# Context keys and values made one sublayer earlier, with reordered routers, queries and attention ends

## The edit

Keys and values of the context are made by a helper. For sublayers 1, 4 and 10 they are made in the self-attention above (0, 3, 9), for 7 inside as before. The wide cross-attention makes six queries ahead of its first scores and the last two behind them. Gated routers make the logits first, take the exponential on ScalarE, and finish the routing behind expert 0's multiplications. The kernelized attention makes its values without a transpose, masks its projection on VectorE, and takes the norms of keys and queries apart. Self-attention normalises all its tiles before the residuals.

```diff
-TABLES = {2: ACT.Silu, 3: ACT.Exp, 5: ACT.Gelu, 6: ACT.Exp, 8: ACT.Gelu, 9: ACT.Exp, 11: ACT.Silu}
+CONTEXT_BV = {1: "x0_bv", 4: None, 7: "x2_bv", 10: None}
+TABLES = {3: ACT.Exp, 5: ACT.Gelu, 6: ACT.Exp, 8: ACT.Gelu, 9: ACT.Exp}
...
+class Context:
...
+    def keys(self, pe, bank):
+        self.arrive(pe)
+        c, _ = self.pieces["wk"]
+        for j in range(self.nj):
+            ins = pe.matmul(bank(j // 4)[:, j % 4 * SC:(j % 4 + 1) * SC], self.w[:, c + j * P:c + (j + 1) * P], self.core.ctxT[:],
+                            start=True, stop=True)
...
+    def spread(self, pe, bank):
+        pe.wait_ge(self.v_kept, self.nv)
+        for c in range(NSPREAD):
+            ins = pe.matmul(bank(c // 4)[:, c % 4 * P:(c % 4 + 1) * P], self.core.spread[0:SC, c * P:(c + 1) * P],
+                            self.V.rearrange("p h d -> p (h d)"), start=True, stop=True)
+        ins.then_inc(self.v_spread, 1)
...
 # self-attention, TensorE
                         column_scores(s, k)
+                        if s == NSTACK - 1 and k == 1:
+                            context.keys(pe, context_bank)
+                            context.values(pe, 0, context_bank(1))
+                        if s == NSTACK - 1 and k == 4:
+                            context.spread(pe, spread_bank)
...
+                pe.wait_ge(context.k_masked, 2)
+                pe.wait_ge(context.v_ready, 1)
                 for t in range(nq):
                     turn_back(range(NSTACK - 1), t)
 # self-attention, VectorE
+                for half in range(2):
+                    context.mask_keys(dve, half, context_bank)
+                context.place_values(dve, spread_bank)
...
-                for t in range(nq + 1):
-                    if t < nq:
-                        normalise(t)
-                    if t >= 1:
-                        residual(t - 1)
+                for t in range(nq):
+                    normalise(t)
+                for t in range(nq):
+                    residual(t)
 # cross-attention, TensorE
+                if inside:
+                    context.keys(pe, context_bank)
+                    context.values(pe, 0, ps_s[:, 0, :])
+                for j in range(min(NJ, 6)):
                     pe.matmul(bank_q(j), weight("wq", j), xnT[:, 0:nt * P], start=True, stop=True).then_inc(q_made, 1)
...
                         if u < 2:
...
+                            if wide:
+                                for j in range(4 * u, 4 * u + 4):
+                                    query_kept(pe, j)
...
+                        if u == 0 and wide:
+                            for j in (6, 7):
+                                pe.matmul(bank_q(j), weight("wq", j), xnT[:, 0:nt * P], start=True, stop=True).then_inc(q_made, 1)
 # feed-forward
-                        pool.tensor_tensor(e_x[:].rearrange("p t e -> p (t e)"), core.const("euler")[:, 0:NT * E],
-                                           e_x[:].rearrange("p t e -> p (t e)"), ALU.pow).then_inc(ex_ready, 1)
...
+                if gated:
+                    route()
                 for e in range(NE + 1):
...
+                if gated:
+                    act.wait_ge(lx_ready, 1)
+                    act.activation(e_x[:], e_x[:], ACT.Exp).then_inc(ex_ready, 1)
...
                             dve.tensor_tensor(hT[:, e % 2, k, :], act_h[:, i % 2, :], ps_g[:, i % 2, 0:S], ALU.mult).then_inc(hid_ready, 1)
+                        if e == 0:
+                            finish_routing()
 # kernelized attention
-                for h in range(NH):
-                    pool.tensor_scalar(proj[:, h, :], st.piece("proj"), core.const("head8")[:, h:h + 1], 0.0, ALU.mult,
-                                       ALU.add).then_inc(proj_ready, 1)
+                dve.tensor_tensor(proj[:], st.piece("proj").unsqueeze(1).to_broadcast([P, NH, M]),
+                                  core.const("head8").unsqueeze(2).to_broadcast([P, NH, M]), ALU.mult).then_inc(proj_ready, 1)
...
-                pe.wait_ge(qkv_kept, 5)
                 for t in range(NT):
-                    ins = pe.transpose(ps_t[:, t * P:(t + 1) * P], O[:, t, :], ident)
-                ins.then_inc(v_turned, 1)
+                    ins = pe.matmul(ps_k[:, 0, t * P:(t + 1) * P], xnT[:, t * P:(t + 1) * P], st.piece("wv"), start=True, stop=True)
+                ins.then_inc(qkv_made, 1)
...
                     weigh(t)
                     if t + 2 < NT:
                         turn(t + 2)
+                    if t == 0:
+                        context.keys(pe, context_k)
+                    if t in (1, 2):
+                        context.values(pe, t - 1, context_v(t - 1))
...
+                pe.wait_ge(context.v_kept, 2)
...
+                    if t < 2:
+                        context.mask_keys(dve, t, context_k)
```

More of the change, by code:

```diff
@@ L266, in scalar, with __init__, arrive, piece @@
                 act.activation(out, bank(t), ACT.Copy)
+class Context:
+    def __init__(self, st, index):
+        core = st.core
+        self.st, self.core, self.index = st, core, index
+        self.wide = index == WIDE
+        self.dh = 64 if self.wide else 8
+        self.pieces = ATT64 if self.wide else ATT8
+        self.nj = NH * self.dh // P
+        self.n_v = min(BANK, self.nj * P)
+        self.nv = self.nj * P // self.n_v
+        self.w = core.arena[index % 2]
+        at = WIDTHS[index]
+        self.KM = self.w[:, at:at + NH * SC].rearrange("p (h s) -> p h s", h=NH)
+        at += NH * SC
+        self.V = self.w[0:SC, at:at + NH * self.dh].rearrange("p (h d) -> p h d", h=NH)
+        at += NH * self.dh
+        n = 2 * NSPREAD * HALF * (self.dh + 1)
+        self.Vb = None if self.wide else self.w[:, at:at + n].rearrange("p (a c h d) -> p a c h d", a=2, c=NSPREAD, h=HALF)
+        self.k_made, self.k_masked = st.sem("ctx_k_made"), st.sem("ctx_k_masked")
+        self.v_made, self.v_kept = st.sem("ctx_v_made"), st.sem("ctx_v_kept")
+        self.v_spread, self.v_ready = st.sem("ctx_v_spread"), st.sem("ctx_v_ready")
+    def arrive(self, engine):
+        core = self.core
+        engine.wait_ge(core.arrived[self.index % 2], 16 * (core.order.index(self.index) // 2 + 1))
+    def piece(self, name):
+        c, n = self.pieces[name]
+        return self.w[:, c:c + n]
+    def keys(self, pe, bank):
[4 more added lines that the diff above has]
+                            start=True, stop=True)
+            if j % 4 == 3 or j == self.nj - 1:
+                ins.then_inc(self.k_made, 1)
+    def values(self, pe, j, bank):
+        c, _ = self.pieces["wv"]
+        name = CONTEXT_BV[self.index]
+        out = bank[0:SC, 0:self.n_v]
+        ins = pe.matmul(out, self.core.ctxT[:], self.w[:, c + j * self.n_v:c + (j + 1) * self.n_v], start=True, stop=name is None)
+        if name:
+            ins = pe.matmul(out, self.core.ones[:, 0:SC], self.core.row(name, j * self.n_v, self.n_v), start=False, stop=True)
+        ins.then_inc(self.v_made, 1)
+    def keep_values(self, act, j, bank):
+        dh, n_v = self.dh, self.n_v
+        act.wait_ge(self.v_made, j + 1)
+        act.activation(self.V[:, j * n_v // dh:(j + 1) * n_v // dh, :],
+                       bank[0:SC, 0:n_v].rearrange("p (h d) -> p h d", d=dh), ACT.Copy).then_inc(self.v_kept, 1)
+    def spread(self, pe, bank):
[4 more added lines that the diff above has]
+        ins.then_inc(self.v_spread, 1)
+    def mask_keys(self, dve, half, bank):
+        heads = slice(half * HALF, (half + 1) * HALF)
+        masks = self.core.const("head64" if self.wide else "head8")[:, heads]
+        if self.wide:
+            dve.wait_ge(self.k_made, half + 1)
+            made = bank(half)[:, 0:4 * SC].rearrange("p (j s) -> p j s", j=4)
+            dve.tensor_tensor(self.KM[:, heads, :].rearrange("p (j a) s -> p j a s", a=2),
+                              made.unsqueeze(2).to_broadcast([P, 4, 2, SC]),
+                              masks.rearrange("p (j a) -> p j a", a=2).unsqueeze(3).to_broadcast([P, 4, 2, SC]),
+                              ALU.mult).then_inc(self.k_masked, 1)
+        else:
+            if half == 0:
+                self.arrive(dve)
+                dve.wait_ge(self.k_made, 1)
+            dve.scalar_tensor_tensor(self.KM[:, heads, :], bank(0)[:, 0:SC].unsqueeze(1).to_broadcast([P, HALF, SC]), self.piece("bk"),
+                                     masks.unsqueeze(2).to_broadcast([P, HALF, SC]), ALU.add, ALU.mult).then_inc(self.k_masked, 1)
+    def place_values(self, dve, bank):
+        dh, own_head = self.dh, self.core.spread_heads
+        dve.wait_ge(self.v_spread, 1)
+        for half in range(2):
+            for c0, c1 in ((0, 4), (4, NSPREAD)):
+                made = bank(c0 // 4)[:, 0:(c1 - c0) * P].rearrange("p (c h d) -> p c h d", h=NH, d=dh)
+                dve.tensor_tensor(self.Vb[:, half, c0:c1, :, 0:dh], made[:, :, half * HALF:(half + 1) * HALF, :],
```

(77 more changed lines are left out.)

147 lines of the change are left out of this document (65 added, 82 removed).

## The program it belongs to

```python
x = x + _L0_attn_ref(_layernorm(x), ...)     # 0: causal, rotary
x = x + _L0_xattn_ref(_layernorm(x), ctx_1024, ...)   # 1: 16 heads of 8
x = x + _L0_ffn_ref(_layernorm(x), ...)      # 2: softmax, top 2, SwiGLU
x = x + _L1_attn_ref(...)                    # 3: kernelized attention
x = x + _L1_xattn_ref(...)                   # 4: 16 heads of 64, gated ("wide")
x = x + _L1_ffn_ref(...)                     # 5: routing given
x = x + _L2_attn_ref(...)                    # 6: talking heads, top 64
x = x + _L2_xattn_ref(...)                   # 7
x = x + _L2_ffn_ref(...)                     # 8: argmax
x = x + _L3_attn_ref(...)                    # 9: attention with a prior
x = x + _L3_xattn_ref(...)                   # 10
x = x + _L3_ffn_ref(...)                     # 11: top 2, softmax, SwiGLU, shared expert

# cross-attention
q = x @ Wq; k = ctx @ Wk; v = ctx @ Wv
attn = softmax(q k^T / sqrt(d)); out = (attn v) @ Wo + bo
# kernelized attention
phi(x) = (exp(x proj - max) * exp(-0.5 |x|^2) + 1e-6) / sqrt(32)
out_h = phiQ (phiK^T V) / (phiQ sum(phiK) + eps)
# router of 2
scores = softmax(x @ gate_w.T); top_scores, sel = top_k(scores, 2)
```

## Baseline

| what | us |
|---|---|
| median of 3 runs (lowest, highest) | 1070.05 (1069.7, 1076.15) |
| profiled execution, and its span on the slowest core | 1074.08, 1072.3 |
| granted TensorE clock, median of the two dies | 0.862, 0.874 |
| TensorE matmul, VectorE, ScalarE, GpSimd busy | 869.9, 698.8, 413.0, 316.6 |
| causal self-attention: first residual starts, last part of xnT starts | 86.32, 95.41 |
| kernelized attention: first product starts | 196.08 |
| last feed-forward: first product; power on GpSimd; first product of expert 1 | 1034.55; 1040.63 for 2.92; 1044.83 |

### Its profile

How to read it: one execution, slowest core, us unless ns; L and a number is a source line. 1 busy time by engine, 2 the same in 40 slices (tenths; PEclk the granted TensorE clock), 3 DMA queues, 4 the chain that set the end, 5 groups by cost and what they waited for, 6 DMA issues and landing times. The chain is left out here.

```text
span 1072.3 us, 15700 instructions; the slowest of 8 cores (1066.7 to 1072.3 us)
## 1 busy us (share of the span) xinstructions
PE 869.9 (81%) x4936; PEld 683.3 (64%) x4936; DVE 698.8 (65%) x2528; ACT 413.0 (39%) x997; POOL 316.6 (30%) x514
## 2 busy tenths in 40 slices
PE   6896869669989887788686785867898899889867
PEld 3564748356869766566575574756776768666557
DVE  4644635555631349999999999999983521454344
ACT  3551323323334355354343333334432244453233
POOL 1000041320011205464535445556670021200022
PEclk9896969878989899798899797888668869889878
DMA  4003000204030000000000000000003020000210
GB/s 115 1 1 114 6 21 1 80 1 158 1 113 2 11 1 1 1 1 1 1 1 1 1 1 1 1 1 2 2 2 133 28 89 1 10 1 1 83 50 7
DMA packets 2820, 27.97 MB, mean 26 GB/s; under 512 B 561, under 2 KB 817, under 8 KB 1714
## 3 DMA queue, kind: packets, MB, share of 16 engines
q1 hardware_dynamic: 2738, 26.96, 7.3%
HBM read 26.83 MB, written 0.13 MB: 25 GB/s over the span
## 5 line engine op out<-in xcount | busy, mean ns | idle before, releaser
L2421 DVE MAX8 top<-arena_even 128x8 f32<-128x192 f32 (+30 forms) x473 | 168.1, 407 | 0.0
L2426 DVE MATCH_REPLACE8 arena_even<-top,arena_even 128x264 f32<-128x264 f32 (+46 forms) x409 | 157.5, 403 | 0.0
L221 POOL TENSOR_TENSOR ln_rstd<-ln_var,consts 128x1 f32<-128x1 f32 x44 | 24.9, 567 | 394.9 <-DVE ln_var L191 392.8
L2314 ACT ACTIVATE arena_odd<-Dk,nb 128x264 f32<-128x264 f32 (+31 forms) x64 | 36.1, 565 | 136.5 <-POOL Dk L2109 136.2
L2194 PE MATMUL ps_c<-post_over,arena_odd 128*128 128x128 f32 (+1 forms) x384 | 72.2, 324 | 13.0 <-ACT ST L2033 6.1
L2173 PE MATMUL ps_m<-arena_even 128*128 128x264 f32 (+55 forms) x112 | 48.1, 517 | 39.2 <-ACT arena_even L2288 39.2
L1513 DVE SCALAR_TENSOR_TENSOR X<-ps_y,cw,X 128x128 f32<-128x128 f32 x90 | 25.7, 345 | 82.8 <-PE ps_y L1360 82.8
L2194 PEld LDWEIGHTS ps_c<-post_over,arena_odd 128*128 128x128 f32 (+1 forms) x384 | 55.9, 212 | 23.2 <-issue 10.2
L2022 PE MATMUL ps_c<-QB,KT 128*128 128x128 f32 (+1 forms) x336 | 53.2, 324 | 21.2 <-ACT AT L2334 20.4
L2107 POOL TENSOR_SCALAR Dk<-Dt,kth 128x520 f32<-128x520 f32 (+24 forms) x25 | 49.4, 1974 | 65.8 <-DVE kth L2437 65.8
L2022 PEld LDWEIGHTS ps_c<-QB,KT 128*128 128x128 f32 (+1 forms) x336 | 49.1, 226 | 21.9 <-issue 21.9
(11 more groups left out here) (422 smaller groups left out, 2175.4 us busy)
## 6 DMA issues: line engine op xcount, KB each, us to landing
arena_even<-w_dram SPq DMA_DIRECT2D x1, 4180.0 KB, 16.1
arena_odd<-w_dram SPq DMA_DIRECT2D x1, 4100.0 KB, 15.3
arena_odd<-w_dram SPq DMA_DIRECT2D x1, 3460.0 KB, 14.7
arena_even<-w_dram SPq DMA_DIRECT2D x1, 3076.0 KB, 12.3
arena_even<-w_dram SPq DMA_DIRECT2D x1, 2944.0 KB, 11.7
arena_odd<-w_dram SPq DMA_DIRECT2D x1, 2306.0 KB, 10.3
arena_even<-w_dram SPq DMA_DIRECT2D x1, 2057.5 KB, 9.8
arena_even<-w_dram SPq DMA_DIRECT2D x1, 1024.0 KB, 10.2
```

The lines of the kernel that those rows point to most:

```text
L2421: dve.max(eight(g, r, half), source(g, r, half)).then_inc(step[g % 2], 1)
L2426: dve.match_replace(source(g, 1, half), eight(g, r, half), source(g, r, half), -BIG).then_inc(step[g % 2], 1)
```

## A guess before measuring

No single engine was taken to bound the kernel; engines hand small pieces to one another at sublayer starts and ends. Net terms 6.5 + 4 + 3.8 + 0.5 + 1.2 + 2.6 + 2.4 = 21 us gave 1049 us, range 1042 to 1057.

## Measured

The edit saved 1.2% of the run time.

The kernel after takes 1060.03 us, median of 4 runs (1058.62 to 1060.47), beside 1072.01 us before (1069.7 to 1076.15): a ratio of 0.9881, 95% interval 0.9847 to 0.9914, 12.0 us less. The forecast was 1049 us, 21 us less.

A forecast was written before the change was run, and what follows sets the result against it.

The forecast's parts named there:

- Routers: Two gated feed-forwards: exponential on ScalarE, with routing after the first expert products, saves 6.5 us in the first, 4 us in the last.
- Narrow starts: Starts of the first and last narrow cross-attentions: queries and scores alone need about 3 us, so each saves some 4.6 us.
- Kernelized start: Start of the kernelized attention: masking the projection at once, making values directly and normalising keys alone first saves 3.8 us.
- Wide start: Start of the wide cross-attention: without keys and values there, queries take the slow start, saving 4 us.
- tail cost: Kernelized attention's tail, where TensorE is busy nearly throughout: the moved context products cost about 3.5 us at the full clock.
- Context work above the narrow ones: Self-attentions above the narrow cross-attentions: moved products and masks cost 3.4 us in the causal one, 2 us in the prior one.
- Causal end: End of the causal self-attention: normalising all four tiles before the residuals ends it 2.4 us earlier.
- The named way to less gain: Saved waits only move TensorE's low-clock stretch onto queries and experts, attention tails pay in full: 1060 us; within 1% 0.07.

## Review

### Why the prediction was wrong

**Main cause of the 12 us gained: the gated routers.** With the two routers alone changed the kernel took 1059.66 us, a ratio of 0.9885, where the whole change has 0.9881; with everything but the routers changed the ratio was 0.9975, with an interval that touches 1. The direction was right, and "faster by over 1%" happened, but 1049 us missed by 11 us, outside the range of 1042 to 1057 us. Two steps failed: the price of the two narrow cross-attentions' starts (3.3 us gained where 9.2 were forecast), and leaving talking heads and the cross-attention behind it out of the sum, which lost 5.8 us together, in talking heads through TensorE's clock. "First maximum" below is the moment, counted from a sublayer's start, at which VectorE gets its first scores; times are medians of the cores.

- **Routers, 10.5 us forecast: right in mechanism, too small.** The power on GpSimd (5.43 us in the first, 2.9 us in the last feed-forward) and the routing behind it held up expert 1. It starts 7.9 instead of 14.3 us, and 5.3 instead of 10.3 us, after the sublayer's start. The sublayers gained 9.1 and 4.7 us. In the first, the wait of 8.14 us had also been followed by a granted clock of 0.50 for 4 us, which is 1.00 now, and by products of 0.63 us that take 0.40 us; the forecast took the wait alone.
- **Narrow starts, 4.6 us each forecast: the term that missed by most.** It said that queries and scores alone need about 3 us. They need about that only at TensorE's full clock. The granted clock is 0.50 in the first 4 us there, before and after, and the first maximum moved from 7.7 to 5.5 us in the first narrow attention and from 5.5 to 4.4 us in the last: 3.3 us together, not 9.2. With the end ahead filled with idle products the clock was 1.00 and the first maximum of the first one came after 3.4 us, close to the forecast's 3. For the last one 4.6 us were never there: its first maximum came after 5.5 us already.
- **Kernelized start, 3.8 us forecast: most of it came, and the clock took half of it back.** The first features came after 8.6 us before and 7.3 us now (7.5 on core 0), 1.3 us gained. But the granted clock in the first 4 us fell from 0.62 to 0.50, and with the routers alone changed, where it was 0.50 too, the unchanged start took 10.2 us. Compared at the same clock the reordering saved 2.9 us, or 2.3 us with the old routers back (8.6 to 6.3 us, on five cores with a clock of 0.60).
- **Wide start, 4 us forecast, 5.7 us measured** to the first maximum (16.4 to 10.7), 4.3 us for the sublayer. Part of it is the clock, 0.52 to 0.60 in the first 4 us instead of 0.50: with the old routers back, on the cores where it was 0.50, the first maximum came after 11.8 us. Its tail cost, 3.5 us forecast, came out at 3.4 us. With the context made inside again the two sublayers together took 111.7 us, with it above 111.1 us, and the kernel 0.9876 of before instead of 0.9881. So moving the context was worth nothing measurable.
- **Context work above the narrow ones: mis-sized the other way.** In the causal attention, from the first column scores of the last stack to the first reciprocal, it took 1.2 us, not 3.4 us: keys and values ran in the waits on ScalarE, and the values were placed before turning back began. The attention with the prior grew by 0.4 us, not 2.
- **Causal end, 2.4 us forecast: right in mechanism.** From the first reciprocal to the end of the last part of xnT it went from 11.2 to 8.2 us, 3.0 us.
- **Unchanged sublayers, not in the sum: the step that the total missed by.** Counted at the places where the change acts (13.8 for the routers, 10.3 for the four starts, 3.0 for the causal end, less 4.6 for the two costly tails) it delivers some 22.5 us. That this is near the forecast's 21 is luck, as the misses of its terms cancel. The sublayers' medians give 15 us. Most of the rest went in talking heads (449.2 to 452.8 us) and the cross-attention behind it (42.9 to 45.1 us). With the old routers and all other parts the two took 450.0 and 41.2 us, and with the routers alone 450.1 and 41.0 us. With idle products at the end of the feed-forward ahead of talking heads they took 448.6 and 45.1 us, and the kernel fell to 1055.59 us (ratio 0.9832). So a full clock at its opening (0.50 for 8 us without the products, 1.00 with them) gave back 4.2 us in talking heads. For the cross-attention behind it no run changed the clock alone; two cores with the same instructions took 41.2 and 44.8 us, and the difference in their windows is that the clock fell to 0.50 some 8 us earlier on the slower one. The rest of the 7 us went behind shortened starts: the first narrow attention's start is 2.2 us shorter and the sublayer only 0.2 us, as on four cores it takes 41.7 to 44.9 us. On a core of 44.9 us the clock was 0.84 in the third 10 us and 0.50 in the last 15 us; on one of 39.8 us it was 1.00 in the third 10 us and 0.82 in the rest.
- **Slowest core.** The time is that of the slowest of 8. It lay 4.5 us above the median core span before (1071.2 against 1066.7) and 5.5 us after (1060.0 against 1054.5), which takes one more microsecond.

The named way to less gain was near: it said that the saved waits would only move the low-clock stretch onto queries and experts, and that the context work in the tails would be paid in full, for 1060 us. It held for the queries but not for the experts, and for one tail (3.4 of 3.5 us) but not for the other two (1.2 of 3.4 and 0.4 of 2 us). That its time was met is luck in part: the clock in sublayers that it didn't mention made up the difference.

What stays open: why all cores of the full change, and few with the old routers, meet talking heads and the cross-attention behind it with the clock falling early. That the moments depend on the work ahead is shown; which moment follows from which work is not. The mean clock alone does not give a sublayer's time either: before, core 0 had a mean of 0.84 over talking heads and took 448.3 us, core 4 had 0.86 and took 450.0 us. With 2.9 us of idling ahead of the feed-forward in front of talking heads the two took 450.3 to 453.4 and mostly 41.7 to 42.9 us, and the kernel 1062.27 us, no faster.

### What to carry to other kernels

Cost what is left of a stage at the clock that the trace shows for its first microseconds, not at that of a full pipeline: taking work off a start whose clock is at the lower level left the rest at that level here (2.2 and 1.1 us gained instead of 4.6 each). Where every engine waits for one slow helper, the repair can pay more than the wait, if TensorE's clock falls behind it: the first feed-forward's start is 6.4 us shorter and the sublayer 9.1 us; in the last it was 5.0 and 4.7 us. Compare a shortened start at the same granted clock before you call its mechanism wrong. When a forecast of 1 or 2% rests on many small terms and a core's TensorE keeps changing its level, read the unchanged stages too: they moved by -0.9 to +3.6 us here, as much as most terms.

### What the hardware showed beyond the forecast

- The same instructions of the cross-attention behind talking heads took 41.2 us on one core and 44.8 us on another of the same execution; the difference in the windows is where the clock fell from 1.00 to 0.50 for good, some 8 us earlier on the slower core.
- In one execution of the kernel with idle products at the ends of three self-attentions, four cores took 1045.6 to 1048.7 us and four 1071.7 to 1075.5 us, two of each kind on each die, at mean clocks of 0.876 to 0.890 and 0.852 to 0.856.
- Fifteen idle products of 128 x 128, none of them used, at the end of one feed-forward made the kernel some 5 us faster (ratio 0.9832 instead of 0.9881). With 9 to 21 at the ends of three self-attentions the first start behind them became 2 us shorter, and the whole kernel took 1076.8 us.
- A repair in one sublayer changed the clock at the next one's start: with the routers alone changed, the kernelized attention began at a granted clock of 0.50 instead of 0.62, and its unchanged start took 10.2 us instead of 8.6.
- GpSimd's power took 5.43 us for 32 elements per partition, 2.92 us for 16 and 0.55 us for 1; ScalarE's exponential of the 32 took 0.23 us.
